# A decoder layer on eight cores: the test for the general path, made and loaded earlier

## The chip, the cores and the metric

The kernel runs on the 8 cores of one Trainium2 chip. Each core has five engines with instruction streams of their own: TensorE (PE, matmuls), VectorE (DVE), ScalarE (ACT), GpSimd (POOL) and SyncE (SP, which issues the DMAs here). They meet only through semaphores. The cores don't talk to each other; each computes 256 of the 2048 rows. The metric is the device time of the slowest core, in microseconds (us).

## The reference

The input `x` has 32 sequences of 64 rows of 256 numbers. Three blocks follow each other, each with a residual and a layer norm over the 256 numbers:

```
x = layernorm(x + attn(x))      # 8 heads, 3 steps of entmax-1.5 attention over a memory of 256 rows
x = layernorm(x + xattn(x, c))  # 16 heads, softmax attention over 64 context rows, latent weights
x = layernorm(x + x @ w.T + b)  # dense
```

In the first block every step needs, for each row and head, the threshold of entmax: the number `tau` for which the sum of `max(s - tau, 0)^2` over the 256 scores is 1. The reference sorts the scores to find it.

## The kernel before

**Two programs.** The kernel doesn't sort. It finds each threshold with iterations. A fast program makes 3 evaluations per step, a general program makes 8 with a safer iteration. The fast program always runs. It keeps the last change of each threshold (`last_step`, 128 x 48 numbers). When all are below a bound the fast result stands; else the general program runs as well and writes the output again. With the inputs of this case the fast result stands, and the general program is only jumped over.

**Tiles and threads.** A core's 256 rows are two tiles of 128. The attention steps run as four threads, "0" to "3": two tiles by two halves of the heads. What follows, from the first projection to the output, is thread "t" for the first tile and "u" for the second. Thread "p" prepares weights. Thread "f" is the flag that decides between the programs.

**The order of the work.** Each engine's stream is written out in full. `TURNS` has one string per engine; each letter takes the next job of that thread. All engines work through their own strings and wait on semaphores where they need each other's results. A wait that stands in a stream holds all that is queued behind it on that engine.

**The flag.** GpSimd's `step_sq` squares `last_step` (it waits for the last threshold of all four threads). VectorE's `worst` (lines 868 and 870) compares with the bound and reduces along the row. TensorE's `turn_worst` (line 1241) transposes the column into a row in PSUM. VectorE's `flag` (lines 874, 876, 878) reduces it and writes one integer to SBUF. The semaphore `flag_step` counts these; 7 means that the integer is there. In the strings all the letters f stand at the end.

**The end.** Behind its string each engine waits for `flag_step` 7 (line 1258), loads the integer into a register (line 1259), and branches past the general program (line 1260). SyncE first waits for both stores of the output (line 603). The block then ends with a barrier over the five engines (line 1265), in which each engine drains and GpSimd collects.

**Jobs named further on.** For a tile: `project` (first projection, line 1063), `residual` (statistics, lines 806 to 813), `norm` (818, 821, for the third block also 824, `out_row`), `queries`, `scores_lat`, `shift` (833, 834), `exp`, `sum` (838, 840), `normalise` (843 on VectorE, 913 on GpSimd), `turn_probs` (1105), `contexts` (1118), `project_lat` (1130), `dense` (1149). Line 796 is VectorE's wait ahead of `residual`, line 949 is GpSimd's scaling of the dense weights (`ffn_wt`), line 908 its power for the reciprocal root, line 645 ScalarE's `scale_row`, line 660 its `contexts_out`, line 648 its `queries_out`.

Of the kernel before, what the change touches and what calls it, by code (L numbers as in the profile page):

```python
# [104 lines left out]
class Plan:  # L105
# [12 lines left out]
    def stages(self):  # L118
        threads = {}
        for n in range(TILES * self.halves):  # L120
            threads[str(n)] = self.attention_stages(self.pairs_of(n))
        for j in range(TILES):
            threads["tu"[j]] = self.tile_stages()
        if self.fast:
            threads["p"] = self.prep_stages()
            threads["f"] = {"POOL": ["step_sq"], "DVE": ["worst", "flag"], "PE": ["turn_worst"]}
            threads["f"] = {eng: [(name, 0, 0, 0) for name in names] for eng, names in threads["f"].items()}
        return threads

# [74 lines left out]
    def slots(self):  # L204

        found, scores, turns = {}, 0, 0
        for c, what in self.order("PE"):
# [9 lines left out]


TURNS = {
    "SP": "ppppptu",  # L220
    "PE": "ppppppp00ppp33221ppp1ppp222222000003033p33131pp1111ppp00000p2022223233333111p111pp0000t22t22tt111t1t"
           "t33t33uuuuttuuututuututuuuf",
    "DVE": "pppppp000p00p00000003033222332223232323223p123021201202321202312321320321031312123120p21211030030301"
           "3010101031031203212313210210120121212121120303032023020302302032300230130230101030310103031030303010"
           "3101001312132121213212312132131210103031310120101201210101020330302023032032030201201231303232020302"
           "3101210201202010022121212212121211313113111113111311311t33t3333333ttttttutuutuuuuutututtuuuuff",
    "ACT": "ppppp00pp33220223p311p2212332022p20100202333p0303122p33pp1011331p1p022330100p20122200233332321p01331"
           "1p02231312200p010222122311pt31tt3133t33tuututuuutuu",
    "POOL": "ppp032p1p23010231ttuputtuuf",
}  # L230


# [54 lines left out]
def decoder_kernel(nc, ins, out):  # L287
    with ExitStack() as ctx:
# [116 lines left out]
            ("mem_step", "x_step", "mem_root_ready", "x_root_ready", "mem_ready", "x_ready", "beta_ready", "idle_ready"))  # L405
        setup, kv_step, diag_ready, ffn_ready = sem("setup"), sem("kv_step"), sem("diag_ready"), sem("ffn_ready")
        flag_step, arrived = sem("flag_step"), sem("arrived")
        N_SETUP = TOP + 3

        def made_by(eng, kind, i):  # L410
# [8 lines left out]
        def programs(plan, w):  # L419
# [142 lines left out]
            def sp_program(sp):  # L562
                def load(n):
                    if n == 0:
                        first, rest = slice(0, 2 * P), slice(2 * P, HEADS * P)
                        sp.dma_start(mem[:, :, :], ins["mem"]).then_inc(ld_mem, 16)
                        sp.dma_start(consts[:, :], ins["consts"]).then_inc(ld_consts, 16)
                        sp.dma_start(x[:, :, :], ins["x"]).then_inc(ld_x, 16)
                        sp.dma_start(wk[:, first], ins["wk"][:, first]).then_inc(ld_wk[0], 16)
                        sp.dma_start(wq[:, 0:1, :, :], ins["wq"][:, 0:1, :, :]).then_inc(ld_wq[0], 16)  # L570
                        sp.dma_start(wk[:, rest], ins["wk"][:, rest]).then_inc(ld_wk[1], 16)
                        sp.dma_start(wq[:, 1:PAIRS, :, :], ins["wq"][:, 1:PAIRS, :, :]).then_inc(ld_wq[1], 16)
                        sp.dma_start(wv[:, :], ins["wv"]).then_inc(ld_wv, 16)
                        sp.dma_start(kv_in[:, :, :, :], ins["kv"]).then_inc(ld_kv, 16)
                        sp.dma_start(tables[:, :], ins["tables"]).then_inc(ld_tables, 16)
                        sp.dma_start(ffn_w[:, :, :], ins["ffn_w"]).then_inc(ld_ffn, 16)
                        sp.dma_start(wo[:, :, :], ins["wo"]).then_inc(ld_wo, 16)
                    elif n == 1:
                        sp.dma_start(xwo[:, :, :], ins["xwo"][:, 0:XHALF, :]).then_inc(ld_xwo, 16)
                        sp.dma_start(kckv[:, :, :], ins["kckv"]).then_inc(ld_kckv, 16)  # L580
                        sp.dma_start(wqr[:, :, :, :], ins["wqr"]).then_inc(ld_small, 16)
                        sp.dma_start(wkr[:, :, :], ins["wkr"]).then_inc(ld_small, 16)
                        sp.dma_start(kcq[:, :, :, :], ins["kcq"][:, 0:XHALF, :, :]).then_inc(ld_kcq, 16)
                        sp.dma_start(xwq[:, :, :], ins["xwq"][:, 0:XHALF, :]).then_inc(ld_xwq, 16)
                    elif n == 2:
                        made_by(sp, "b", 1)
                        sp.dma_start(xwo[:, :, :], ins["xwo"][:, XHALF:XH, :]).then_inc(ld_xwo, 16)
                    elif n == 3:
                        made_by(sp, "r", 0)
                        sp.dma_start(kcq[:, :, :, :], ins["kcq"][:, XHALF:XH, :, :]).then_inc(ld_kcq, 16)  # L590
                    elif n == 4:
                        made_by(sp, "a", 1)
                        sp.dma_start(xwq[:, :, :], ins["xwq"][:, XHALF:XH, :]).then_inc(ld_xwq, 16)

                for c, (stage, s, e, q) in plan.order("SP"):
                    if stage == "load":
                        load(s)
                    elif stage == "store":
                        j = "tu".index(c)
                        sp.wait_ge(w.out_ready[j], 1)  # L600
                        sp.dma_start(out[P * j:P * (j + 1), :], out_row[:, j, :]).then_inc(w.out_stored[j], 16)
                for j in range(TILES):
                    sp.wait_ge(w.out_stored[j], 16)


            def act_program(act):
# [67 lines left out]
                for c, (stage, s, e, q) in plan.order("ACT"):  # L674
                    if c == "p":
                        prepare(stage, s)
                    elif c in "tu":
                        later("tu".index(c), stage, s, q)
                    else:
                        attend(int(c), stage, s, e, q)  # L680


            def dve_program(dve):
# [181 lines left out]
                def judge(stage):  # L865
                    if stage == "worst":

                        nc.vector.tensor_scalar(settled[:, :], step_sq[:, :], LAST_STEP ** 2, -1.0, ALU.is_le,
                                                ALU.mult)._wait_ge(flag_step, 1).then_inc(flag_step, 1)
                        nc.vector.tensor_reduce(worst[:, :], settled[:, :], AX_X, ALU.max)._wait_ge(  # L870
                            flag_step, 2).then_inc(flag_step, 1)
                    elif stage == "flag":

                        nc.vector.tensor_reduce(worst_all[:, :], banks[0:1, slots["f", ("turn_worst", 0, 0, 0)], 0:P], AX_X,
                                                ALU.max)._wait_ge(flag_step, 4).then_inc(flag_step, 1)
                        nc.vector.tensor_scalar(too_far[:, :], worst_all[:, :], 1.0, None, ALU.add)._wait_ge(
                            flag_step, 5).then_inc(flag_step, 1)
                        nc.vector.tensor_copy(flag[:, :], too_far[:, :])._wait_ge(flag_step, 6).then_inc(flag_step, 1)

                for c, (stage, s, e, q) in plan.order("DVE"):  # L880
                    if c == "p":
# [9 lines left out]
            def pool_program(pool):  # L891
# [60 lines left out]
                def judge(stage):  # L952
                    if stage == "step_sq":
                        for n in threads:
                            pool.wait_ge(w.solve_step[n], solved(STEPS - 1, last))
                        steps = last_step[:, :, :, :].rearrange("p j s h -> p (j s h)")
                        nc.gpsimd.tensor_tensor(step_sq[:, :], steps, steps, ALU.mult).then_inc(flag_step, 1)

                for c, (stage, s, e, q) in plan.order("POOL"):
                    if c == "p":  # L960
# [9 lines left out]
            def pe_program(pe):  # L970
# [264 lines left out]
                for c, what in plan.order("PE"):  # L1235
                    if c == "p":
                        prepare(what[1], what)
                    elif c == "f":
                        pe.wait_ge(flag_step, 3)
                        bank_free(slots[c, what], c, what)  # L1240
# [10 lines left out]
        general_plan = Plan(False)  # L1251
        general = programs(general_plan, Signals(sem, "general_", general_plan))

        def both_paths(eng, n):

            fast[n](eng)
            asked = eng.alloc_register("general_asked")
            eng.wait_ge(flag_step, 7)
            eng.reg_load(asked, flag[0:1, 0:1])
            with eng.If_ne(asked, 0):  # L1260
                eng.drain().then_inc(arrived, 1)
                eng.wait_ge(arrived, 5)
                general[n](eng)
# [1 line left out]
        with nc.Block() as block:  # L1265
            @block.gpsimd
            def _(pool):
                both_paths(pool, 0)

            @block.sync  # L1270
            def _(sp):
                both_paths(sp, 1)

            @block.scalar
            def _(act):
                both_paths(act, 2)

            @block.vector
            def _(dve):
                both_paths(dve, 3)  # L1280

            @block.tensor
            def _(pe):
                both_paths(pe, 4)


def rope_tables():
# [72 lines left out]
```

## Time and profile before

| what | us |
|---|---|
| median of 3 runs (lowest to highest) | 178.33 (177.79 to 178.51) |
| the profiled execution's own time | 179.13 |
| its span on the slowest core, core 5 | 177.6 |
| spans of the eight cores | 175.1 to 177.6 |
| busy on core 5: TensorE, VectorE, ScalarE, GpSimd | 149.7, 139.9, 95.9, 18.2 |

The span runs from the first to the last instruction of a core. The time also holds what lies around it, 1.5 us here. All moments are us from the start of core 5's span. "Busy" doesn't count register, branch, semaphore and DMA-issuing instructions; these stand under the names of the queues, as DVEq or SPq.

### The profile page before, as it was taken

What the parts mean: (1) busy time and instruction counts of PE and PEld (TensorE: products, weight loads), DVE (VectorE), ACT (ScalarE), POOL (GpSimd) and SP (SyncE); (2) the same over time, 40 slices, a digit from 0 to 9 for tenths busy, and PEclk for the clock granted to TensorE, in tenths of its full rate; (3) what the DMA queues carried; (4) which work ended last, traced back from release to release, by engine and by line L of the source; (5) the groups of instructions that cost most, each with busy time, mean ns of one, the idle gap of its engine ahead of it and who ended that gap; (6) DMA issues with size and microseconds to landing.
All of it is one profiled execution on the core that took longest, in us unless ns stands there. A gap on an engine that the chain in (4) does not pass through costs nothing.

```text
span 177.6 us, 3534 instructions; the slowest of 8 cores (175.1 to 177.6 us)
## 1 busy us (share of the span) xinstructions
PE 149.7 (84%) x1127; PEld 129.0 (73%) x1127; DVE 139.9 (79%) x595; ACT 95.9 (54%) x222; POOL 18.2 (10%) x63
## 2 busy tenths in 40 slices
PE   6779994978599998969999999999999979889500
PEld 6658873458397786759898899987799868668200
DVE  2613789999989999899999999999955873974550
ACT  2231416593945978598678787497664423330000
POOL 3200003241000001000000001000010240211110
PEclk9999997899969999995799999999999999999985
DMA  4999999910000035500000015000000000000000
GB/s 77 248 292 323 325 238 220 227 52 2 0 6 0 0 103 166 148 2 4 0 0 2 0 28 218 0 0 0 0 4 4 2 0 4 0 0 0 30 30 11
DMA packets 3238, 12.26 MB, mean 69 GB/s; under 512 B 368, under 2 KB 1136, under 8 KB 2288
## 3 DMA queue, kind: packets, MB, share of 16 engines
q1 hardware_dynamic: 3216, 12.00, 24.4%
q8 instruction: 10, 0.16, 0.4%
q14 instruction: 12, 0.10, 0.2%
HBM read 11.74 MB, written 0.26 MB: 68 GB/s over the span
## 4 chain that ended last, share of the span: by engine, by line
PE 45%; DVE 34%; ACT 7%; issue 5%; DMA 5%; POOL 1%; DVEq 0%; ACTq 0%; SPq 0%
PE banks L1045 12%; DVE moments L728 11%; PE banks L1023 6%; PE banks L1032 5%; PE banks L1083 4%; DVE top L696 4%; ACT resid L621 4%; DMA xwo<-xwo_dram 3%; PE banks L1063 3%; PE banks L1183 3%; PE banks L1130 2%; DVE resid L720 2%; ACT weights_t L630 2%; PE banks L1096 1%; PE banks L1118 1%
## 5 line engine op out<-in xcount | busy, mean ns | idle before, releaser
L728 DVE BATCH_NORM_STATS2 moments<-resid 128x6 f32<-128x512 f32 x72 | 47.9, 693 | 2.7 <-ACT resid L621 1.8
L621 ACT ACTIVATE resid<-resid,neg_u 128x256 f32<-128x256 f32 x84 | 36.6, 502 | 11.7 <-DVE neg_u L762 6.3
L1045 PE MATMUL banks<-weights_t,v 128*128 128x128 f32 x192 | 27.7, 298 | 2.9 <-ACT weights_t L630 2.5
L1045 PEld LDWEIGHTS banks<-weights_t,v 128*128 128x128 f32 x192 | 25.1, 207 | 5.7 <-ACT weights_t L630 4.6
L614 ACT ACTIVATE resid<-banks,neg_low 128x256 f32<-128x256 f32 x48 | 19.3, 477 | 7.7 <-DVE neg_low L714 7.4
L1008 PE MATMUL banks<-idle 128*128 128x128 f32 x152 | 20.5, 293 | 2.5 <-POOL idle L919 1.4
L1008 PEld LDWEIGHTS banks<-idle 128*128 128x128 f32 x152 | 19.7, 209 | 3.4 <-issue 3.3
L696 DVE MAX8 top<-banks 128x8 f32<-128x256 f32 x48 | 18.0, 420 | 4.6 <-PE banks L1023 4.5
L630 ACT ACTIVATE weights_t<-banks 128x512 f32<-128x512 f32 x24 | 13.9, 595 | 7.7 <-PE banks L1032 7.7
L720 DVE TENSOR_SCALAR resid<-resid,neg_u 128x256 f32<-128x256 f32 x60 | 17.7, 344 | 0.1
L1023 PE MATMUL banks<-k_t,xi_t 128*128 128x256 f32 x64 | 16.2, 387 | 0.0
L1032 PE MATMUL banks<-consts,resid 128*128 128x128 f32 x96 | 14.6, 288 | 1.1 <-DVE resid L720 1.0
L1032 PEld LDWEIGHTS banks<-consts,resid 128*128 128x128 f32 x96 | 11.7, 149 | 3.8 <-DVE resid L720 2.6
L1023 PEld LDWEIGHTS banks<-k_t,xi_t 128*128 128x128 f32 x64 | 11.5, 195 | 1.3
L634 ACT ACTIVATE xi_t<-banks 128x256 f32<-128x256 f32 x24 | 9.1, 383 | 5.7 <-PE banks L1045 5.7
L898 POOL TENSOR_TENSOR span<-top,neg_low 128x4 f32<-128x4 f32 x12 | 2.6, 214 | 91.0 <-DVE neg_low L714 91.0
L1023 PE MATMUL banks<-k_t,q_t 128*128 128x256 f32 x32 | 8.8, 417 | 2.2 <-ACT resid L614 2.2
L1023 PEld LDWEIGHTS banks<-k_t,q_t 128*128 128x128 f32 x32 | 6.4, 206 | 4.2 <-issue 3.4
L1083 PE MATMUL banks<-row_t,latent_q 128*128 128x128 f32 x64 | 7.6, 276 | 0.7 <-ACT row_t L642 0.7
L1183 PE MATMUL banks<-x_t,wq 128*128 128x256 f32 x32 | 7.6, 381 | 0.5 <-ACT x_t L493 0.5
L1083 PEld LDWEIGHTS banks<-row_t,latent_q 128*128 128x128 f32 x64 | 7.3, 192 | 0.9 <-ACT row_t L642 0.9
L1063 PE MATMUL banks<-wo,xi_t 128*128 128x256 f32 x32 | 7.6, 379 | 0.0
(131 smaller groups left out, 226.5 us busy)
## 6 DMA issues: line engine op xcount, KB each, us to landing
xwo<-xwo_dram SPq DMA_DIRECT2D x2, 1024.0 KB, 11.2
xwq<-xwq_dram SPq DMA_DIRECT2D x2, 1024.0 KB, 15.9
kcq<-kcq_dram SPq DMA_DIRECT2D x2, 768.0 KB, 15.3
wo<-wo_dram SPq DMA_DIRECT2D x1, 1024.0 KB, 13.3
wq<-wq_dram SPq DMA_DIRECT2D x1, 768.0 KB, 8.2
wqr<-wqr_dram SPq DMA_DIRECT2D x1, 768.0 KB, 19.3
wv<-wv_dram SPq DMA_DIRECT2D x1, 512.0 KB, 9.6
kckv<-kckv_dram SPq DMA_DIRECT2D x1, 512.0 KB, 18.2
```

The lines of the kernel that those rows point to most:

```text
L614: ins_ = nc.scalar.activation(by_head(resid0, j)[:, h, :], bank[:, h % 2, :], ACT.Relu, bias=neg_low[:, j, h:h + 1])._wait_ge(w.bound_step ...
L621: ins_ = nc.scalar.activation(by_head(resid, j)[:, h, :], by_head(resid0, j)[:, h, :], ACT.Relu, bias=neg_u[:, j, h:h + 1])._wait_ge(w.sol ...
L630: nc.scalar.activation(weights_t[:, j, 2 * k:2 * k + 2, :], halves(slots[str(n), ("turn", s, 0, k)]), ACT.Square)._wait_ge(w.weights_turne ...
L696: ins_ = nc.vector.max(top[:, j, h, :], bank[:, h % 2, :])._wait_ge(w.scores_ready[n], pair_count(s, k))
L720: ins_ = nc.vector.tensor_scalar(by_head(resid, j)[:, h, :], by_head(resid0, j)[:, h, :], neg_u[:, j, h:h + 1], 0.0, ALU.add, ALU.max)._wa ...
L728: ins_ = nc.vector.bn_stats(moments[:, j, 2 * k:2 * k + 2, :].rearrange("p h m -> p (h m)"), r.rearrange("p h n -> p n h"))._wait_ge(there ...
L1008: matmul(banks[:, bank, 0:P], idle[:, :], idle[:, :], start=True, stop=True)
L1023: ins_ = matmul(halves(bank)[:, h % 2, :], query, k_t[:, h, :], start=True, stop=True)
L1032: ins_ = transpose(quarters(bank)[:, 2 * (h % 2) + t, :], by_head(resid, j)[:, h, P * t:P * (t + 1)], ident)
L1045: ins_ = matmul(quarters(bank)[:, h % 2, :], v[:, t, P * h:P * (h + 1)], weights_t[:, j, h, P * t:P * (t + 1)], start=(t == 0), stop=(t == ...
L1063: ins_ = matmul(banks[:, one, 0:HID], xi_t[:, j, h, :], wo[:, h, :], start=False, stop=(h == HEADS - 1))
L1083: ins_ = matmul(chunks(j)[:, g, :], latent_q[:, t, P * g:P * (g + 1)], row_t[:, j, t, :], start=(t == 0), stop=(t == CT - 1))
```

## The change

The flag gets an `ask` job on each of the five engines: the wait for `flag_step` 7 and the register load that stood behind the string. The letters f move inside the strings. All other jobs keep their order on every engine. The branch stays where it was, behind the last job.

- GpSimd: `step_sq` behind the first tile's first root, `ask` behind its last job.
- VectorE: `worst` between the first tile's two `shift` stages, `flag` ahead of the second tile's first `norm`, `ask` behind the second tile's `normalise` and ahead of the first tile's second `residual`.
- TensorE: `turn_worst` behind the second tile's `project`, `ask` between the first tile's `project_lat` and the second tile's `turn_probs`.
- ScalarE: `ask` between the second tile's `queries_out` and the first tile's `contexts_out`.
- SyncE: `ask` ahead of the first tile's store.

```diff
-            threads["f"] = {"POOL": ["step_sq"], "DVE": ["worst", "flag"], "PE": ["turn_worst"]}
+            threads["f"] = {"POOL": ["step_sq", "ask"], "DVE": ["worst", "flag", "ask"], "PE": ["turn_worst", "ask"],
+                            "ACT": ["ask"], "SP": ["ask"]}
...
 TURNS = {
-    "SP": "ppppptu",
+    "SP": "pppppftu",
...
-           "t33t33uuuuttuuututuututuuuf",
+           "t33t33uuuufttuuututfuututuuu",
...
-           "3101210201202010022121212212121211313113111113111311311t33t3333333ttttttutuutuuuuutututtuuuuff",
+           "3101210201202010022121212212121211313113111113111311311t33t3333333ttfttttutfuutuuuuuftututtuuuu",
...
-           "1p02231312200p010222122311pt31tt3133t33tuututuuutuu",
-    "POOL": "ppp032p1p23010231ttuputtuuf",
+           "1p02231312200p010222122311pt31tt3133t33tuutuftuuutuu",
+    "POOL": "ppp032p1p23010231tftuputtuuf",
 }
...
+        asked = {}
+
+        def ask(eng, name):
+
+            asked[name] = eng.alloc_register("general_asked")
+            eng.wait_ge(flag_step, 7)
+            eng.reg_load(asked[name], flag[0:1, 0:1])
...
+                    elif stage == "ask":
+                        ask(sp, "SP")
...
-        def both_paths(eng, n):
+        def both_paths(eng, name, n):
 
             fast[n](eng)
-            asked = eng.alloc_register("general_asked")
-            eng.wait_ge(flag_step, 7)
-            eng.reg_load(asked, flag[0:1, 0:1])
-            with eng.If_ne(asked, 0):
+            with eng.If_ne(asked[name], 0):
                 eng.drain().then_inc(arrived, 1)
                 eng.wait_ge(arrived, 5)
                 general[n](eng)
```

The other four engines get the same two lines in their loops over the jobs as SyncE.

## Rows read from the trace of the kernel before

**Rows 1.** Spans and granted TensorE clock of the cores.
```profile
core 5: 177.6 us, clock 0.946
```

**Rows 2.** Timeline from 160 to the end: start, us, engine, line, operation [idle before].
```profile
166.41 0.38 ACT L663 ACTIVATE row_t<-banks 128x256 f32<-128x256 f32 x1 [6.57 <-PE banks L1138]
...
166.85 1.13 PE L1149 MATMUL banks<-ffn_wt,row_t 128*128 128x256 f32 x4
...
170.54 0.41 DVE L824 TENSOR_SCALAR out_row<-y,row_mv,row_rstd 128x256 f32<-128x256 f32 x1
...
171.08 0.20 DVE L870 TENSOR_REDUCE worst<-settled 128x1 f32<-128x48 f32 x1
...
171.84 0.28 DVE L874 TENSOR_REDUCE worst_all<-banks 1x1 f32<-1x128 f32 x1 [0.56 <-PE banks L1241]
...
172.33 0.14 DVE L878 CAST flag<-too_far 1x1 int32<-1x1 f32 x1
```

**Rows 3.** Line 1259, the register load: ns min/median/max, first and last start.
```profile
L1259 DVEq TENSOR_LOAD <-flag x1: 547/547/547, 172.6 to 172.6; - x1
```

**Rows 4.** Line 1260, the branch past the general program.
```profile
L1260 POOLq COMPARE_BRANCH  x1: 45/45/45, 173.1 to 173.1; - x1
L1260 DVEq COMPARE_BRANCH  x1: 72/72/72, 173.1 to 173.1; - x1
L1260 PEldq COMPARE_BRANCH  x1: 4072/4072/4072, 173.2 to 173.2; - x1
```

**Rows 5.** Line 1265, the drains ahead of the barrier that ends the block.
```profile
L1265 SPq DRAIN  x1: 7/7/7, 173.5 to 173.5; - x1
...
L1265 DVEq DRAIN  x1: 22/22/22, 176.0 to 176.0; - x1
L1265 PEldq DRAIN  x1: 38/38/38, 177.3 to 177.3; - x1
```

**Rows 6.** Line 603, SyncE's wait for the last store, from 172 on.
```profile
L603 SPq EVENT_SEMAPHORE  x1: 17/17/17, 172.8 to 172.8; - x1
```

**Rows 7.** Timeline of VectorE and of GpSimd between 128 and 150.
```profile
132.90 0.16 DVE L759 TENSOR_TENSOR neg_u<-neg_u,last_step 128x4 f32<-128x4 f32 x1
...
142.26 0.43 DVE L806 BATCH_NORM_STATS2 row_stats<-banks 128x6 f32<-128x256 f32 x1 [0.61 <-PE banks L1063]
...
144.29 0.68 DVE L818 SCALAR_TENSOR_TENSOR root_miss<-root_guess,half_var 128x1 f32<-128x1 f32 x1
...
148.51 0.69 DVE L828 COPY resid<-banks 128x512 f32<-128x512 f32 x1 [2.86 <-PE banks L1083]
...
140.06 1.04 POOL L913 TENSOR_TENSOR resid<-resid,row_inv 128x512 f32<-128x512 f32 x1 [10.82 <-DVE row_inv L840]
...
144.23 1.41 POOL L949 TENSOR_TENSOR ffn_wt<-ffn_w,tables 128x256 f32<-128x256 f32 x2
```

**Rows 8.** Timeline of TensorE between 137 and 145.
```profile
142.00 1.04 PE L1105 MATMUL banks<-consts,resid 128*128 128x128 f32 x8
143.58 0.41 PE L1073 MATMUL banks<-consts,off_mean 128*128 128x128 f32 x2 [0.55 <-DVE off_mean L809]
```

**Rows 9.** Timeline of ScalarE between 143 and 151.
```profile
146.72 0.60 ACT L648 ACTIVATE resid<-banks 128x512 f32<-128x512 f32 x1
149.60 0.60 ACT L660 ACTIVATE resid<-banks 128x512 f32<-128x512 f32 x1 [2.28 <-PE banks L1118]
```

**Rows 10.** Timeline of VectorE between 153 and 158.
```profile
155.24 0.75 DVE L843 TENSOR_TENSOR resid<-resid,row_inv 128x512 f32<-128x512 f32 x1
155.91 0.42 DVE L806 BATCH_NORM_STATS2 row_stats<-banks 128x6 f32<-128x256 f32 x1
```

**Rows 11.** Line 796, VectorE's wait ahead of `residual`, between 154 and 157.
```profile
L796 DVEq EVENT_SEMAPHORE  x1: 21/21/21, 155.2 to 155.2; - x1
```

**Rows 12.** Timeline of TensorE between 151 and 157.
```profile
155.49 0.66 PE L1105 MATMUL banks<-consts,resid 128*128 128x128 f32 x4 [0.79 <-POOL resid L913]
```

**Rows 13.** Windows: stretch, us, busy of five engines, granted clock, DMA share, GB/s.
```profile
144.00:156.00 12.00, 10.54 (x135) 9.10 (x136) 8.07 (x15) 4.02 (x7) 2.67 (x4) 1.00 0.00 1
```

More of the change, by code:

```diff
@@ L676, in act_program @@
                         prepare(stage, s)
+                    elif c == "f":
+                        ask(act, "ACT")
                     elif c in "tu":
@@ L878, in judge @@
                         nc.vector.tensor_copy(flag[:, :], too_far[:, :])._wait_ge(flag_step, 6).then_inc(flag_step, 1)
+                    elif stage == "ask":
+                        ask(dve, "DVE")
                 for c, (stage, s, e, q) in plan.order("DVE"):
@@ L957, in judge @@
                         nc.gpsimd.tensor_tensor(step_sq[:, :], steps, steps, ALU.mult).then_inc(flag_step, 1)
+                    elif stage == "ask":
+                        ask(pool, "POOL")
                 for c, (stage, s, e, q) in plan.order("POOL"):
@@ L1237, in pe_program @@
                         prepare(what[1], what)
+                    elif c == "f" and what[0] == "ask":
+                        ask(pe, "PE")
                     elif c == "f":
@@ L1267, in _ @@
             def _(pool):
-                both_paths(pool, 0)
+                both_paths(pool, "POOL", 0)
             @block.sync
             def _(sp):
-                both_paths(sp, 1)
+                both_paths(sp, "SP", 1)
             @block.scalar
             def _(act):
-                both_paths(act, 2)
+                both_paths(act, "ACT", 2)
             @block.vector
             def _(dve):
-                both_paths(dve, 3)
+                both_paths(dve, "DVE", 3)
             @block.tensor
             def _(pe):
-                both_paths(pe, 4)
+                both_paths(pe, "PE", 4)
 def rope_tables():
```

## The prediction

> **What bounds the kernel now.** I read the spans of the cores first: core 5 is the slowest, 177.6 us [rows 1], so I work on core 5. Next the timeline of its last 12 us [rows 2]. ScalarE starts its last job at 166.41, TensorE's last matmuls run from 166.85 to 167.98, and VectorE makes the last output (`out_row`) from 170.54 to 170.95. Only then comes the chain of the convergence flag: `worst` ends at 171.28, the flag itself at 172.33 + 0.14 = 172.47. The reader should see that no engine has a data instruction after that, and that the span still has 5.1 us to go.
>
> What fills these 5.1 us stands in the views of single lines. The load of the flag into a register takes VectorE 0.547 us from 172.6 [rows 3]. Then comes the branch past the general program [rows 4]. On GpSimd it takes 45 ns from 173.1. On VectorE the instruction itself is 72 ns from 173.1, but the engine's next instruction, the drain at the end of the block, comes only at 176.0. On TensorE the branch lasts 4072 ns. The drains [rows 5] give the order in which the engines arrive at the final barrier: SyncE 173.5, VectorE 176.0, TensorE 177.3; from TensorE's drain to the end of the span it is 0.3 us. So the end is set by one chain: last output, flag, register load, TensorE's branch, barrier. SyncE is no part of it: the store of the last tile has landed at 172.8 [rows 6].
>
> **What the change does to the tail.** With the flag made and loaded earlier, an engine can branch as soon as its own last job is issued.
> TensorE: its last matmul is issued before 168.0; 4.07 us of branch end at 172.1 at the latest. ScalarE: last job from 166.41; even a branch as dear as TensorE's ends near 171. GpSimd: its `ask` stays behind its last job, the root that `out_row` needs, so it is done before 170.5, plus a load of about 0.5 and a branch of 0.1, some 171.1. SyncE: store landed at 172.8, branch and drain 0.1 to 0.2 (GpSimd's branch is 45 ns; SyncE's drain stands at 173.5), some 173.0. VectorE: `out_row` is issued at 170.54, and from branch to drain it needed 176.0 - 173.1 = 2.9 us, so its drain comes at 173.4. VectorE is last. Add 0.3 from the last drain to the end of the span: 173.7, against 177.6.
>
> Does the branch start when `out_row` is issued, or when it has ended? [rows 10, 11] speak for the first: VectorE's wait at line 796 runs at 155.2, while the multiplication ahead of it runs from 155.24 to 155.99; the instruction stream of this engine runs ahead of its arithmetic. I take the issue; the other end is 0.4 us more (0.41 is `out_row`'s length). Of the 2.9 us I keep all. Its bounds: below, 0.1 as on GpSimd; above, TensorE's 4.07, which is 1.2 more. VectorE's own row is nearest.
>
> The Trainium skill has a price for such a branch: "Advanced Engine Details and Errata", section Control Flow Timing, gives about 108 ns for a compare-and-branch. By that figure VectorE would arrive at 170.7 and SyncE would set the end; the rows on VectorE and TensorE disagree with it, those on GpSimd agree.
>
> **The moved and added work, part by part.** *GpSimd's square* moves behind the first tile's root. Behind it on that queue stands the first tile's `normalise`, which starts at 140.06 after 10.82 us of idle time [rows 7]; the last threshold is there at 132.90 + 0.16 = 133.06 [rows 7], so the square is hidden; without that cover it would cost some 0.3.
> *`worst` on VectorE* goes between the first tile's two `shift` stages. In the old place the two instructions took 171.28 - 170.95 = 0.33 us. Queued behind them are shift, sum and normalise of the first tile, then the second tile's statistics, which start at 142.26 after 0.61 us of waiting for TensorE [rows 7]. 0.33 goes into 0.61. Gone is the cover if TensorE's projection came 0.3 us earlier; nothing moves it.
> *The transpose on TensorE* goes behind the second tile's projection. Eight transposes take 1.04 us, so one takes 0.13; two waits are added. Behind the next transposes TensorE waits 0.55 us for VectorE (143.58) [rows 8]. Hidden; 0.2 if it weren't.
> *`flag` on VectorE*, three instructions, goes ahead of the second tile's `norm` at 144.29. Old length 172.47 - 171.84 = 0.63. The upper bound is the row there: `root_miss` on a 128x1 column took 0.68 while GpSimd ran `ffn_wt` from 144.23 to 145.64, so three such make 2.0. Afterwards VectorE is idle for 2.86 us until 148.51 [rows 7]. ScalarE's `scale_row` is later by the same 0.6 to 2.0, and its jobs behind it ended at 147.32, with 2.28 idle until 149.60 [rows 9]. Up to 1.1 is free; at 2.0 the jobs there, and with them TensorE's contexts, might come up to 0.9 late. I take 0.6, hence nothing.
> *`ask` on ScalarE* stands in that same idle time, on SyncE ahead of the first tile's store, which can't come before the statistics of 155.91 [rows 10], with nothing else queued. Hidden.
> *`ask` on VectorE* is the one on the path: behind the second tile's `normalise` (155.24) and ahead of the first tile's statistics (155.91) [rows 10], where VectorE has no idle time. The wait is fulfilled since 145 to 146. The load takes 0.547. Since the wait at line 796 ran at 155.2, the load can run from about 155.3 to 155.85 under the 0.75 us of `normalise`; the statistics then come at most 0.05 late. Other end: the load starts when `normalise` has ended, 155.99 + 0.55 + 0.05, that is 0.7 late. I take 0.04, as the wait's row shows the stream ahead of the arithmetic. Everything behind it (`probs_out`, contexts, dense, the last projection) follows on the path, so a stall here arrives at the end whole.
> *`ask` on TensorE* stands ahead of transposes that start at 155.49 after 0.79 us of waiting for GpSimd [rows 12]. A load of 0.55 fits. Without the cover it would be 0.55.
>
> **Sum.** 177.6 - 173.7 = 3.9, less 0.04: 3.8 us. The profiled execution's own time is 179.13, which becomes 175.3; the median of the runs is 178.33, 0.8 lower, and becomes 174.5.
>
> **Rivals.**
> A. The load doesn't overlap on VectorE. For it: all five loads of before ran on idle engines. Against it: the wait at 155.2. Gain 3.8 - 0.7 = 3.1, 175.2.
> B. A branch of some 4.1 us is last: VectorE's becomes as long as TensorE's, or something holds TensorE until the last output. For it: TensorE's own 4072 ns show that such a length occurs. Against it: TensorE has 1.3 us to spare. Then 170.54 + 4.07 + 0.3 = 174.9, gain 2.7, 175.6.
> C. VectorE's branch is short too, as on GpSimd. Then SyncE sets the end: 173.0 + 0.3 = 173.3, gain 4.3, 174.0. Against it: nothing makes VectorE's general program shorter. By the figure of the Trainium skill above this would be the likeliest case.
> D. The change doesn't do what it says: the 5.1 us don't depend on the flag's time but follow the last store or some other event. Then 178.3. Against it: TensorE's branch starts right behind its load.
> E. Slower: TensorE gets the lower clock (1.2 in place of 2.4 GHz) in the last projections, since the added waits alter what it does there. From 144 to 156 it is busy 10.54 of 12 us at a granted clock of 1.00 [rows 13], so half the clock would add up to 10.5 there. It decides from 3.8 + 0.9 = 4.7 us, that is from 4.7 of these 10.5 us of work done at half the clock; half of the work, 5.3 us, gives 174.5 + 5.3 = 179.8. For it: the mean clock of core 5 is 0.946 [rows 1], so it falls somewhere. Against it: 1.00 through this stretch, and one transpose more.
>
> **How the numbers follow.** Forecast 0.68, A 0.13, B 0.08, C 0.05, D 0.03, E 0.03. The likeliest case gives 174.5. Below, C reaches to 174.0, and the runs of before lie 0.5 under their median, which gives 173.4. Above, A and B reach 175.6, and with the 0.4 of an end of `out_row` that is waited for, 176.0. What a measurement of this kernel can tell from no change is about 0.5%, 0.9 us. A, B, C and the forecast are all faster by more: 0.94. D is the same: 0.03. E is slower: 0.03.
>
> **What would show it.** In the profile after: VectorE's last data instruction is `out_row`; its drain is the last one, 2.8 to 3.0 us behind the issue of `out_row`; TensorE's branch starts before 168.0 on the old scale; SyncE's wait for VectorE at the barrier is under 1 us; the flag is made between 144.5 and 146.5; VectorE's load starts near 155.3 inside `normalise`, and the statistics behind it start within 0.1 us. I'd be wrong if that gap were 0.6 or more, if TensorE's drain were still last, or if a granted clock under 1 appeared between 144 and 168.

## The result and the profile after

The changed kernel takes 175.75 us (median of 4 runs, 175.71 to 175.85), the kernel before 178.3 (177.79 to 178.51) beside it. The ratio is 0.986 [0.984, 0.988]: 2.55 us or 1.4% faster. The forecast was 174.5, with 173.4 to 176.0 as its range. The direction and the main mechanism came as said; one step, which engine comes last at the end, did not. The gain was 1.25 us smaller than the 3.8 of the sum. (Some executions in which one die ran slower than the other are left out of every ratio; medians below are over the executions that remain.)

Slowest is now core 1, where core 5 was slowest before [rows 1]:

```profile
core 1: 174.2 us, clock 0.964
```

The lines of the loads and of the branches answer to [rows 3, 4]. The columns are ns min/median/max, then first and last start:

```profile
L415 SPq TENSOR_LOAD <-flag x1: 457/457/457, 145.2 to 145.2; - x1
...
L415 DVEq TENSOR_LOAD <-flag x1: 547/547/547, 155.6 to 155.6; - x1
...
```

```profile
L1275 PEldq COMPARE_BRANCH  x1: 3585/3585/3585, 167.2 to 167.2; - x1
L1275 POOLq COMPARE_BRANCH  x1: 45/45/45, 170.4 to 170.4; - x1
L1275 DVEq COMPARE_BRANCH  x1: 72/72/72, 170.9 to 170.9; - x1
L1275 SPq COMPARE_BRANCH  x1: 45/45/45, 173.9 to 173.9; - x1
```

The branches stood together at 173.1 to 173.4. Now each stands where its engine's own work ends: TensorE's at 167.2, VectorE's at 170.9, at the issue of `out_row`. The drains [rows 5] changed their order (ScalarE's and GpSimd's, at 169.3 and 170.5, are left out):

```profile
L1280 PEldq DRAIN  x1: 38/38/38, 170.8 to 170.8; - x1
L1280 DVEq DRAIN  x1: 22/22/22, 173.7 to 173.7; - x1
L1280 SPq DRAIN  x1: 7/7/7, 174.0 to 174.0; - x1
```

TensorE was last at 177.3; now it is done at 170.8 and VectorE at 173.7. The last one, though, is SyncE, which the prediction had down as waiting. SyncE waits for the store of the last tile. The timeline (start, us) and the line of that wait (which answers to [rows 6]) show why:

```profile
170.87 0.41 DVE L836 TENSOR_SCALAR out_row<-y,row_mv,row_rstd 128x256 f32<-128x256 f32 x1
171.36 0.34 SPq L609 DMA_DIRECT2D out_dram<-out_row  x1
```

```profile
L613 SPq EVENT_SEMAPHORE  x2: 17/17/17, 171.7 to 173.8; - x2
```

The store is issued 0.49 after the start of `out_row` and has landed 2.4 later, at 173.8. Before, the same store took 1.75 (on core 5 from 171.0 to 172.8). What else the DMA engines moved between issue and landing stands in the view of the DMA queues (packets, MB, share of 16 engines), first of the kernel before, then of the one after:

```profile
q1 hardware_dynamic: 144, 0.13, 21.3%
...
out_dram<-out_row SPq DMA_DIRECT2D x1, 128.0 KB, 1.7
```

```profile
q1 hardware_dynamic: 144, 0.13, 16.9%
q8 instruction: 1, 0.02, 2.7%
q14 instruction: 1, 0.01, 0.9%
```

In both, the store's 144 packets. After the change, two packets more, marked as instructions, one of about 16 KB (the page counts 11 for 0.18 MB on q8) and one of about 8 KB (12 for 0.10 MB on q14). The one on q8 starts 0.8 behind the end of TensorE's branch, the one on q14 1.0 behind the start of VectorE's.

To compare whole kernels, I split each core's span in three, in the profiled execution: "front" up to the start of the instruction that makes the last threshold, "stretch" from there to the start of the second tile's `out_row`, and "tail" from there to the end. Landing is from the issue of the last store to the end of SyncE's wait for it. The stretch is the same on all eight cores to 0.1.

| kernel | front, mean / longest | stretch | tail, mean (range) | landing, mean (range) |
|---|---|---|---|---|
| before | 131.70 / 132.90 | 37.64 | 6.92 (6.56 to 7.11) | 1.75 (1.74 to 1.76) |
| after | 131.47 / 133.17 | 37.70 | 3.34 (3.14 to 3.53) | 2.38 (2.09 to 2.59) |

The tail is shorter by 3.6, the stretch longer by 0.06. The rest of a difference between two runs is the front, which the change doesn't touch and in which the cores differ by 2 to 3 us from one another.

### The profile page after: what moved, and what is told of

Read it like the earlier page. It is cut to its first block, busy times and chain, and to the rows that moved or that the text cites. A ratio compares the mean times of both kernels' runs of the same rounds, so it can differ in the third digit from the quotient of the medians.

```text
span 174.2 us, 3534 instructions; the slowest of 8 cores (171.6 to 174.2 us)
## 1 busy us (share of the span) xinstructions
PE 148.0 (85%) x1127; PEld 128.1 (74%) x1127; DVE 139.3 (80%) x595; ACT 95.9 (55%) x222; POOL 18.4 (11%) x63
## 4 chain that ended last, share of the span: by engine, by line
PE 53%; DVE 26%; ACT 7%; DMA 5%; issue 5%; POOL 1%; DVEq 0%; ACTq 0%; SPq 0%
PE banks L1061 12%; PE banks L1039 7%; DVE moments L740 6%; PE banks L1048 5%; PE banks L1099 4%; PE banks L1236 4%; PE banks L1024 4%; DMA xwo<-xwo_dram 4%; PE banks L1199 3%; ACT resid L631 3%; DVE top L708 3%; PE banks L1227 2%; PE banks L1146 2%; ACT weights_t L640 2%; DVE row_nmax L845 2%
## 5 line engine op out<-in xcount | busy, mean ns | idle before, releaser
L1039 PE MATMUL banks<-k_t,q_t 128*128 128x256 f32 x32 | 7.8, 384 | 2.2 <-ACT resid L624 2.2
L1039 PEld LDWEIGHTS banks<-k_t,q_t 128*128 128x128 f32 x32 | 5.9, 190 | 4.1 <-issue 3.4
L1236 PEld LDWEIGHTS banks<-wk,xwq 128*128 128x128 f32 x64 | 7.4, 192 | 0.3 <-issue 0.3
```

The costliest lines, as they stand in the source:

```text
L1039: ins_ = matmul(halves(bank)[:, h % 2, :], query, k_t[:, h, :], start=True, stop=True)
L1236: ins_ = matmul(bank[:, at:at + XD], xwq[:, h % XHALF, P * c:P * (c + 1)], m_sb[:, h // 2, h % 2, :], start=True, stop=True)
```

## The experiments

### The kernel before, and the one after, run again

No edit: the first question is whether the missing 1.25 us are the measurement's or the kernel's.

> The kernel before, unchanged, for the spans of all cores in several executions. Theory (the profiled execution of before was a long one ahead of the tail): the slowest core's span is 176.3 to 177.0 in most executions, against 177.6 in the profile, while the tail (start of the last out_row to the end of the span) stays 6.6 to 7.1 on every core. Rival (the changed kernel lost 0.9 us ahead of the tail): the slowest spans here are near 177.6 and the mean over cores is 3.5 above that of the changed kernel.

The kernel before against itself gives 0.999 [0.997, 1.001], 178.64 us. Its tail is 6.80 on the mean (6.61 to 7.01), its stretch 37.64. Its slowest core spans 176.1 to 177.6 us over 11 executions, mean 176.9 (only 4 of the 11 lie in the 176.3 to 177.0 that were expected of most); the 177.6 on which the prediction stood was the top of this. The profiled execution of before was a long one, by 0.8 against its own median; that of after (175.77) was not. A sum made on core 5 of this execution and taken over to the median is too large for that reason alone.

> The changed kernel, unchanged, on the chip of this call. Theory: the tail is 3.1 to 3.5 in place of 6.6 to 7.1, the stretch ahead of it 0.05 to 0.06 longer, so the mean over cores is 3.3 to 3.5 below that of before and the time 2.6 to 3.4 us below. Rival (something ahead of the last threshold got slower): the mean over cores is less than 3.1 below, and the moment of the last threshold is later on most cores than in the two profiles of before (130.4 to 132.9).

175.65 us, ratio 0.983 [0.980, 0.985]. Its tail is 3.50 (3.30 to 3.92), its stretch 37.70. The mean span over cores and executions is 172.87 against 175.89 before, 3.0 less, where the theory had 3.3 to 3.5 and the rival less than 3.1. Its fronts are 131.86 on the mean, 0.2 later than in the two profiles of before (131.70 and 131.66), so this run alone doesn't rule the rival out. All profiles together speak against it: the fronts are 131.75 on the mean in the ten profiles of changed kernels and 131.68 in the two of before, no later beyond their scatter (some 0.2). Tail and stretch of the profiled executions give 3.3; the comparison that follows gives 3.45 for the mean spans, so that 0.3 is no more than two comparisons differ by.

> The changed kernel once more, as the partner of the next run. Theory: tail 3.1 to 3.9, on the mean of the cores 3.3 to 3.5; store landing 2.1 to 3.0; the stretch from the last threshold to the last out_row 37.70; time 175.4 to 175.9.

On another chip the ratio is 0.979 [0.975, 0.984], 175.97 against 179.27; tail 3.61, stretch 37.70, tail and time a little above what was expected. The three gains are 2.55, 2.99 and 3.30 us, 2.95 on the mean. So the size of the gain is known to about 0.4 us, and some 0.4 of the shortfall in the first comparison is within that. What the later landing of the store adds to the shortfall is small, 0.2 to 0.45 (tails of 3.34 to 3.61 for the 3.16 of the sum), but it is there in all three.

### Without the general program on TensorE, on VectorE, on all engines

The two instruction packets (the expectations speak of pages) come close behind TensorE's branch and during VectorE's. If they are what holds back the store, they should vanish with the program that is jumped over. The edit is the same for one engine or for all five:

```diff
-            with eng.If_ne(asked[name], 0):
+            if name not in ("PE",):
+                with eng.If_ne(asked[name], 0):
...
```

> The changed kernel with TensorE's general program and its branch left out. Theory (the page that TensorE fetches behind its branch shares the DMA engines with the last store): the store lands 1.75 to 2.0 us after its issue in place of 2.1 to 2.6, SyncE drains 2.45 to 2.7 after the start of out_row, VectorE's drain at 2.8 to 3.0 is last on every core, tail 3.0 to 3.25 on all cores in place of 3.1 to 3.5. Rival (VectorE's own page delays the store): landing stays at 2.1 to 2.6 and the tail doesn't move. Time 0.1 to 0.3 us below the changed kernel by the theory, equal by the rival.

> The changed kernel with VectorE's general program and its branch left out. Theory: VectorE drains 0.4 to 0.6 after the start of out_row, SyncE is last on every core, TensorE's page still shares with the store, landing 2.0 to 2.5, tail 2.9 to 3.4. Rival (VectorE's page is what delays the store): landing 1.75, SyncE drains at 2.45, tail 2.65 to 2.7, time 0.6 us below the changed kernel.

> The changed kernel with the general program and the branch left out on all five engines. Theory: no page is fetched at the end, landing 1.75, SyncE is last, tail 2.5 to 2.7, time 0.7 to 0.9 us below the changed kernel; this is the floor of what the order of the flag can give. Rival (the store is slower for a reason other than pages of instructions, as the store itself is new in nothing): landing stays 2.1 to 2.6, tail 2.9 to 3.4.

| kernel | us | ratio | tail | landing |
|---|---|---|---|---|
| after, run again | 175.65 | 0.983 [0.980, 0.985] | 3.50 (3.30 to 3.92) | 2.56 (2.31 to 2.99) |
| without TensorE's | 175.28 | 0.982 [0.979, 0.984] | 3.17 (3.06 to 3.24) | 2.09 (2.02 to 2.21) |
| without VectorE's | 175.73 | 0.984 [0.981, 0.986] | 3.56 (3.27 to 4.11) | 2.62 (2.34 to 3.18) |
| without all | 174.96 | 0.980 [0.977, 0.982] | 2.51 (2.50 to 2.53) | 1.75 (1.74 to 1.76) |

The last three were timed beside each other, the first on another chip, and all four ratios overlap: the times don't tell these kernels from the kernel after. Among the last three the mean spans over cores and executions, 172.46, 172.92 and 171.93, stand in the order of the tails.

The view of the DMA queues between issue and landing of the last store, first without TensorE's (core 2), then without VectorE's (core 3), then without all (core 3); the line of the store's own 144 packets is left out where it says nothing new:

```profile
...
q14 instruction: 1, 0.01, 1.4%
...
out_dram<-out_row SPq DMA_DIRECT2D x1, 128.0 KB, 2.0
```

```profile
...
q8 instruction: 1, 0.02, 2.9%
...
out_dram<-out_row SPq DMA_DIRECT2D x1, 128.0 KB, 2.8
```

```profile
q1 hardware_dynamic: 144, 0.13, 21.1%
...
out_dram<-out_row SPq DMA_DIRECT2D x1, 128.0 KB, 1.7
```

So in this stretch the packet on q8 is TensorE's and the one on q14 VectorE's; take one engine's general program out and its packet is gone. (Two packets on q14 that come with ScalarE's branch lie ahead of the store.) With both gone the store lands after 1.75, as it did in the kernel before and as the theory had it. With VectorE's packet alone it takes 2.02 to 2.21, more than the 1.75 to 2.0 expected and at the lower edge of the rival's 2.1 to 2.6. With TensorE's alone it takes 2.34 to 3.18, also more than expected, and as long as with both; the rival's case didn't come. The store is cut in 16 parts. Without the packets all parts have reported 1.35 to 1.39 after the issue; with VectorE's packet one of the 16 is late (1.54 to 1.74), with TensorE's one (1.84 to 2.66), with both two. So as many parts are late as there are packets. It would follow if a packet held back the part that shares its DMA engine; which engine moved which packet is not shown in these traces.

The drains of these kernels, in the same order, say who ends the span:

```profile
L1281 PEldq DRAIN  x1: 1173/1173/1173, 166.9 to 166.9; - x1
...
L1281 SPq DRAIN  x1: 7/7/7, 173.3 to 173.3; - x1
L1281 DVEq DRAIN  x1: 57/57/57, 173.5 to 173.5; - x1
```

```profile
L1281 DVEq DRAIN  x1: 453/453/453, 170.9 to 170.9; - x1
L1281 PEldq DRAIN  x1: 38/38/38, 170.9 to 170.9; - x1
L1281 SPq DRAIN  x1: 7/7/7, 174.5 to 174.5; - x1
```

```profile
L1281 DVEq DRAIN  x1: 451/451/451, 171.1 to 171.1; - x1
...
L1281 SPq DRAIN  x1: 7/7/7, 173.4 to 173.4; - x1
```

Without TensorE's packet VectorE is last, as the prediction had it, and the tail is 3.17: that is the predicted tail (173.7 - 170.54 = 3.16), and not the rival's unchanged one. Without VectorE's branch nothing is won, since SyncE is later than VectorE anyway. Only with both gone does the span get as short as the store alone lets it, 2.51.

### The loads left at the end

Which part of the change pays: the flag made early, or the load ahead of the last job? Here `worst`, `turn_worst` and `flag` keep their new places, but each engine loads behind its string.

```diff
-    "SP": "pppppftu",
+    "SP": "ppppptu",
...
-           "...ttfttttutfuutuuuuuftututtuuuu",
+           "...ttfttttutfuutuuuuuutututtuuuu",
...
             fast[n](eng)
+            ask(eng, name)
```

The letters of `ask` go from the other three strings too.

> The changed kernel with the five waits and register loads back behind the last jobs; the flag itself is still made early. Theory: each branch comes 0.5 to 0.6 later; VectorE drains 3.3 to 3.6 after the start of out_row in place of 2.8 to 3.0; SyncE's load of 0.46 follows its wait for the store and SyncE drains at 2.9 to 3.6; the stretch ahead of the tail is 0.05 shorter than in the changed kernel; tail 3.6 to 3.9, time 0.3 to 0.5 us above the changed kernel, some 2.5 below before. Rival (the early load is what pays, the order of the flag little): the time is 1.5 us or more above the changed kernel.

176.98 us, 0.991 [0.989, 0.994]: 1.3 us slower than the kernel after beside it, where the theory had 0.3 to 0.5; the rival's 1.5 or more is the nearer one. The tail is 4.71 (3.96 to 5.32). On core 5, SyncE's load, the last drains, and the queues between issue and landing:

```profile
L414 SPq TENSOR_LOAD <-flag x1: 462/462/462, 174.2 to 174.2; - x1
```

```profile
...
L1280 DVEq DRAIN  x1: 23/23/23, 173.9 to 173.9; - x1
L1280 SPq DRAIN  x1: 7/7/7, 174.8 to 174.8; - x1
```

```profile
...
q8 instruction: 1, 0.02, 2.3%
q14 instruction: 1, 0.01, 0.7%
...
out_dram<-out_row SPq DMA_DIRECT2D x1, 128.0 KB, 3.2
```

Two things add up. SyncE's own load, 0.46, stands behind the landing, on the path. And TensorE's branch starts 0.65 later against the store, so that its packet falls 0.5 to 1.1 after the issue, amid the store's data: the landing takes 3.2 to 3.85 there. On core 4, where the packet came 1.32 after the issue, it took 1.98. VectorE's drain is later by 0.65 than in the kernel after beside it, the load and what lies around it, but SyncE's is later still on seven of the eight cores. The early flag alone thus gives 1.66 us of the gain against the kernel before (178.64), where the whole change gives 2.99 in the same comparison; the early loads give the rest.

### VectorE's load without its cover

The prediction gave VectorE's load 0.04 because it runs under the 0.75 us of `normalise`, and 0.7 if it didn't (rival A). Here it goes one job on, behind the first tile's second `residual`, whose last instruction is short:

```diff
-           "...ttfttttutfuutuuuuuftututtuuuu",
+           "...ttfttttutfuutuuuuutfututtuuuu",
```

> The changed kernel with VectorE's ask one job later, behind the first tile's second residual (whose last instruction takes 0.14) and ahead of the second tile's probs_out. Theory (the load of 0.547 is hidden only by the 0.75 us of normalise, since the stream runs ahead of the arithmetic): probs_out starts 0.45 to 0.6 later behind the statistics than in the changed kernel, and the last out_row, and the time with it, 0.35 to 0.55 later. Rival (a load holds nothing but the branch that reads the register): no difference within 0.1.

In the timeline and in the line of the load, on core 7:

```profile
156.68 0.14 DVE L825 TENSOR_SCALAR half_var<-row_mv 128x1 f32<-128x1 f32 x1
157.27 0.69 DVE L859 COPY resid<-banks 128x512 f32<-128x512 f32 x1 [0.44 <-issue]
```

```profile
L415 DVEq TENSOR_LOAD <-flag x1: 542/542/542, 156.7 to 156.7; - x1
```

VectorE is idle for 0.44 with nothing to wait for, and the stretch grows from 37.70 to 38.17 on all cores: 0.47 more than in the kernel after, as the theory had it (the rival had no difference within 0.1). The mean span over cores and executions is 173.41, 0.54 more than after's 172.87; the time of the slowest core is 175.82 (ratio 0.988 [0.984, 0.991]), too close to after's to tell by itself. Here the load costs about what its cover doesn't hold (0.54 less 0.14).

### TensorE's branch held back

If TensorE's packet comes too near to the store, it can be moved: TensorE waits at the end of its string for a step of the last tile's third `residual`, some 2 us later.

```diff
+                if plan.fast:
+                    pe.wait_ge(w.row_step[1], ROW["residual", 2, 0] - 4)
```

> The changed kernel with one wait more on TensorE: ahead of its branch it waits until VectorE has read the last projection. Theory (it is the moment of TensorE's second page that delays the store, not that there is one): the branch comes 1.8 later, the second page some 2 us behind the issue of the store in place of 0 to 0.4, the store lands in 2.0 to 2.25 in place of 2.1 to 2.6, TensorE drains 1.6 to 2.0 after the start of out_row, VectorE is last at 2.8 to 3.0, tail 3.0 to 3.25, time 0.2 to 0.5 us below the changed kernel, as with TensorE's general program left out. Rival (a page anywhere near costs the same, or TensorE becomes last): no gain, or slower by up to 0.5.

> The kernel with TensorE's later branch once more, with as many executions as its partner on the same chip, since the first pair left a gain in the tails (0.3) and none in the time. Theory: the tail is 0.2 to 0.4 shorter on the mean of the cores, and the mean span of the cores with it, the time 0.1 to 0.4 below its partner. Rival (the tails of profiled executions don't show what the timed ones do): no difference in the mean span within 0.15.

On core 5 of the first run, the branch, the drains, and the queues between issue and landing:

```profile
L1277 PEldq COMPARE_BRANCH  x1: 3768/3768/3768, 169.4 to 169.4; - x1
```

```profile
L1282 PEldq DRAIN  x1: 38/38/38, 173.3 to 173.3; - x1
L1282 SPq DRAIN  x1: 7/7/7, 174.1 to 174.1; - x1
L1282 DVEq DRAIN  x1: 22/22/22, 174.1 to 174.1; - x1
```

```profile
...
q14 instruction: 1, 0.01, 1.1%
...
out_dram<-out_row SPq DMA_DIRECT2D x1, 128.0 KB, 2.1
```

TensorE's packet now comes 1.75 to 2.6 after the issue, behind the store's data; the landing takes 2.05 to 2.27 (2.04 to 2.26 the second time), and SyncE and VectorE arrive within 0.15 of each other, VectorE last. The tail is 3.21 and 3.19, against 3.50 and 3.61 of the kernel after beside them. The times don't show it: 175.63 against 175.65, then 175.70 against 175.97, ratios 0.983 [0.980, 0.986] and 0.979 [0.975, 0.983]; the mean span over cores is 0.37 less the first time and 0.11 more the second (173.11 against 173.00), which is the rival's case of the second run. 0.3 of 176 us is under what these measurements tell. That this version is faster than the kernel after is shown in the tail of the profiled executions and not in the time.

## Why the prediction was right, and where it was not

**What bounded the end.** Right. The chain flag, load, TensorE's branch, barrier is gone from the end, and the tail fell from 6.9 to 3.3 to 3.6. Rival D (the 5.1 us follow something else) is out. Rival E too: core 1 has a granted clock of 1.00 from 144 to 156 and from 156 to 168, as before.

**The branches.** Right. TensorE's starts at 167.2 and takes 3.6; VectorE's starts with the issue of `out_row` (0.01 behind it) and leads to the drain 2.8 to 3.2 later, for the 2.9 assumed. So the issue and not the end of the last instruction counts, and rival B's 4.1 us at the end didn't occur. The 108 ns of the Trainium skill ("Advanced Engine Details and Errata", Control Flow Timing) are near GpSimd and SyncE here (0.16 to 0.17 from branch to drain) and far from VectorE (2.8 to 3.2) and TensorE (3.45 to 4.2). A neighbouring rule in the Trainium skill ("Runtime: NRT & Kernel Launch", Instruction fetch mechanics) says that a taken branch to a target outside the loaded pages must fetch the target's page by DMA first. The traces agree: the packets on q8 and q14 come with these branches and go with them; on core 1 TensorE's first one starts 1.0 behind the branch, and its next instruction comes 2.6 after that. The packet that meets the store is TensorE's second, 0.8 behind the end of the branch; why it is fetched is not shown.

**SyncE.** This is the step that failed: "SyncE: store landed at 172.8, branch and drain 0.1 to 0.2 [...], some 173.0. [...] VectorE is last." I took the landing of before as a constant. It was 1.75 only because no other packets were in its way: there all the branches came after the store had landed. The change moves the branches ahead, and with them the instruction packets that they fetch, into the time of the store. It lands after 2.1 to 2.6 (up to 3.0 in the two repeats), SyncE is last on six of the eight cores, and the tail is 3.34 to 3.61 for the 3.16 of the sum. Rival C had the place right (SyncE sets the end) with the opposite reason and sign: not VectorE early, but the store late. That 175.75 still lies in the range is partly luck: the sum gave 174.5, and the end of the range in which it lies was held open for rivals A and B and for a wait for the end of `out_row`, and none of these came.

**The middle.** Right in sum: 0.04 was forecast, the stretch grew by 0.06. Of its parts, in the timeline of core 1, answering to [rows 7, 8, 10]:

```profile
137.41 0.69 DVE L846 TENSOR_TENSOR resid<-banks,row_nmax 128x512 f32<-128x512 f32 x1
138.01 0.18 DVE L880 TENSOR_SCALAR settled<-step_sq 128x48 f32<-128x48 f32 x1
138.23 0.20 DVE L882 TENSOR_REDUCE worst<-settled 128x1 f32<-128x48 f32 x1
138.66 0.69 DVE L845 TENSOR_REDUCE row_nmax<-banks 128x8 f32<-128x512 f32 x1 [0.23 <-issue]
...
144.46 0.27 DVE L886 TENSOR_REDUCE worst_all<-banks 1x1 f32<-1x128 f32 x1
...
144.94 0.14 DVE L890 CAST flag<-too_far 1x1 int32<-1x1 f32 x1
145.03 0.22 DVE L830 SCALAR_TENSOR_TENSOR root_miss<-root_guess,half_var 128x1 f32<-128x1 f32 x1
...
155.49 0.75 DVE L855 TENSOR_TENSOR resid<-resid,row_inv 128x512 f32<-128x512 f32 x1
156.22 0.43 DVE L818 BATCH_NORM_STATS2 row_stats<-banks 128x6 f32<-128x256 f32 x1
```

and, of the kernel before, the first two `shift` instructions that `worst` now stands between (core 5):

```profile
137.14 0.69 DVE L834 TENSOR_TENSOR resid<-banks,row_nmax 128x512 f32<-128x512 f32 x1
137.75 0.68 DVE L833 TENSOR_REDUCE row_nmax<-banks 128x8 f32<-128x512 f32 x1
```

`worst` was mis-sized: 138.66 - 137.41 = 1.25 from one `shift` instruction to the next, where it was 137.75 - 137.14 = 0.61 in the kernel before, so it cost 0.64 and not 0.33. Its own two instructions are short, but 0.23 more goes by behind them, in which VectorE waits for nothing that the profile shows ("issue"). It just went into the 0.61 of slack: the statistics behind it come 9.36 after the last threshold in both kernels. `flag` took 0.62 for 0.63 and cost nothing, as `root_miss` behind it now takes 0.22 where it took 0.68 [rows 7]: the three instructions stand in the time that `root_miss` took longer before, beside GpSimd's scaling. That the scaling is what held it up was not tested. VectorE's load starts at 155.6 inside `normalise` (155.49 to 156.24), and the statistics come 0.73 after the start of `normalise`, 0.67 before: 0.06 for the forecast 0.04. Rival A is out.

**The sum.** 3.8 was forecast. Slowest core against slowest core, the profiled executions give 177.60 - 174.24 = 3.36: the tail 3.69, the front -0.27, the stretch -0.06. So of the 1.25 that the gain fell short, the failed step is only 0.2 (a tail of 3.37 on core 1 for the 3.16 of the sum), and 0.27 is the front, which differs between any two executions. To the medians' 2.55 another 0.8 is missing, since the profiled execution of before lay 0.8 above its median. I saw that, and still carried over a gain that was measured on its slowest core, whose tail (7.06) lies above the mean of the cores (6.92 and 6.80). Over three comparisons the gain is 2.95; tails and stretches account for 3.3.

## What to carry to other kernels

A step at the end that doesn't need the last results (here a flag and its register load) is worth moving ahead of each engine's last job, under an instruction long enough to cover it. But ask what the moved step fetches: a transfer's duration read from the trace of before holds only as long as nothing new runs beside it, and a branch over a long program brought instruction packets of its own here. Make the sum over the mean of the cores and of several executions, not over the slowest core of one.

## What the runs showed of the chip

- A branch past a long program took 3.45 to 4.2 us on TensorE and 2.8 to 3.2 on VectorE until the next instruction, 2.4 to 3.1 on ScalarE, 0.16 to 0.17 on GpSimd and SyncE.
- With TensorE's branch came two packets of 16 KB, the first 0.9 to 1.6 us after its start, the second 0.65 to 1.35 after its end. The landing of a 128 KB store depended on when the second one came: from 0.1 ahead of the issue to 0.5 after it, 2.1 to 3.2; 0.5 to 1.1 after, 2.6 to 3.85; 1.3 or more after, 1.98 to 2.27. With VectorE's 8 KB packet alone it took 2.02 to 2.21, with none 1.74 to 1.87.
- The load of a register from SBUF took 457 to 547 ns. On VectorE it overlapped what the engine was already executing (0.06 us lost under an instruction of 0.75) and held the stream behind it (0.47 lost behind one of 0.14).
